# Keys turned by DMA instead of by TensorE and ScalarE in a gated linear attention loop, and one VectorE clip moved ahead of the score mask

## The chip, the cores and the metric

One Trainium2 chip, eight cores. Each core runs the same program on its own slice of tokens. The metric is the device time in microseconds of the slowest of the eight cores; a shorter time is better.

## The reference

Four sequences of 4096 tokens, model width 1024, eight heads of 128. The layer is a gated linear attention followed by a two-layer feed-forward net with ternary weights, each with a residual and a layer norm:

```python
q = _l2norm((x @ Wq).reshape(Bb, Tt, H, DK))
k = _l2norm((x @ Wk).reshape(Bb, Tt, H, DK))
v = (x @ Wv).reshape(Bb, Tt, H, DV)
alpha = jax.nn.sigmoid(x @ Wg).reshape(Bb, Tt, H, DK)
def step(S, qkva):
    q_t, k_t, v_t, a_t = qkva
    S = a_t[..., None] * S + k_t[..., None] * v_t[:, :, None, :]
    o_t = jnp.einsum('bhkv,bhk->bhv', S, q_t)
    return (S, o_t)
...
x = _layernorm(x + attention(x) @ Wo)
x = _layernorm(x + bitlinear(gelu(bitlinear(x, w1, b1)), w2, b2))
```

`bitlinear` quantizes its input per row to integers of at most 127 and its weights to -1, 0 and 1 times their mean absolute value. The mean is over the whole matrix, so every weight is read once for the mean and once more to be made ternary.

## The kernel before

A core takes 2048 tokens of one sequence and 256 tokens ahead of them. The program has four stages.

1. **Start** (to about 105 us): x is loaded, V is computed for all tokens, and the first 20 pieces of the feed-forward weights (128x1024 float32, 512 KB each) are averaged on VectorE.
2. **The attention loop** (105 to 478 us), which the change touches. It is written out by hand. A unit `u` is one head (`u // 5`) and one stretch of tokens: the first unit of a head is the 256-token prefix (no queries and no outputs), the other four have 512 tokens, in four blocks of 128. There are 40 units. A turn `u` of the loop works on several units at once: gates of `u + 2`, keys, queries and norms of `u + 1`, scores, state and outputs of `u`.
3. **Output projection and first norm** of the first token tiles (478 to 552 us).
4. **The feed-forward loop** over 16 tiles of 128 tokens (552 to 1028 us).

Every engine walks through its own list of instructions in order; semaphores tie the lists together. The lists of one turn before the change:

- **TensorE (PE)**: `gate(u+2)`, `scores(u)`, `turn_keys(u)` (four transposes of the decayed keys KD into the PSUM tile ps_t), `key(u+1)`, `key_value(u)` (the products of KT and VS), `query(u+1)`, `norms(u+1)`, `outs(u)`.
- **ScalarE (ACT)**: `decays(u+1)` (L676, L677), `pair_decay(u+1)` (L688), `gate_log(u+2)` (L662, L665), `scale_w` of the turn's first ternary piece (L730), `key_turned(u)` (L707, the copy of ps_t into KT), `key_square(u+1)` (L694), `mean_a`, the other `scale_w`, `rnorm(u+1)` (L713, L715), `query_square(u+1)` (L700).
- **VectorE (DVE)**: `score_mask(u)` (L877), `scan(u+2)` (L851), the first `clip` (L949), `add_state` and `scale_state` of blocks 0 and 1 (L903, L914), `key_decay(u+1)` (L861, which writes KD), the same for blocks 2 and 3, `clamp(u+1)` (L885), `query_decay(u+1)` (L869), `out_scale(u)` (L923), the other clips, `mean_v` (L930).
- **GpSimd (POOL)**: `pair_product`, `scale_v`, `low_part`, and per head the loads of the three weight slices.
- **SyncE (SP)**: it loads the weight pieces into a ring of six buffers (L268, L270), each load held until the piece six places earlier has been consumed (for a ternary piece: clipped), and stores the outputs of a unit (L283). In the feed-forward loop it issues the DMA transposes (L273, L291, L298).

A ternary piece is scaled by ACT (`scale_w`) and clipped by DVE (`clip`). From turn 4 on a turn handles one or two ternary pieces (two or three from turn 21); the last piece scaled in a turn is clipped in the next one. The list `jobs` of DVE in turn `u` is therefore the last piece of turn `u - 1`, then the pieces of `u` but the last. Up to turn 20 the turns still average pieces as well.

Of the kernel before, what the change touches and what calls it, by code (L numbers as in the profile page):

```python
# [11 lines left out]
AF = mybir.ActivationFunctionType  # L12
# [4 lines left out]
def build_program(TW=2048, PFX=256):  # L17
# [7 lines left out]
    NU, NQ = H8 * UH, H8 * NSG  # L25
# [22 lines left out]
    with ExitStack() as ctx:  # L48
# [7 lines left out]
        below = e(nc.sbuf_tensor("below", [128, 2048], BF16))  # L56
# [12 lines left out]
        def sem(name):  # L69
            return e(nc.semaphore(name))  # L70
# [16 lines left out]
        gate_mm, gate_exp, gate_ln, gate_scan = sem("gate_mm"), sem("gate_exp"), sem("gate_ln"), sem("gate_scan")  # L87
        dec_e, dec_p, dec_x = sem("dec_e"), sem("dec_p"), sem("dec_x")

        key_mm, key_sq, key_dec, key_tr, key_tt = (sem("key_mm"), sem("key_sq"), sem("key_dec"),  # L90
                                                   sem("key_tr"), sem("key_tt"))
        val_rk = sem("val_rk")

        qry_mm, qry_sq, qry_lo, qry_dec = sem("qry_mm"), sem("qry_sq"), sem("qry_lo"), sem("qry_dec")
# [28 lines left out]
        def take16(n):  # L123
            bo[0] += n
            return work[:, bo[0] - n:bo[0]]
# [4 lines left out]
        WG, WK, WQ = [[wts[:, k * 3072 + i * 1024:k * 3072 + (i + 1) * 1024] for k in range(2)] for i in range(3)]  # L130
        GL, FS, EB = take32(520), take32(520), take32(1024)
        SQK, SQQ, SQL = take16(512), take32(512), take16(512)
        KD, KT, AM, TS = take16(512), take16(512), take16(512), take16(512)
        QD = [take16(512), take16(512)]
        VS = [take16(512), take16(512)]
        OST = [take16(512), take16(512)]
# [60 lines left out]
        ps_m = pt6[:, 512:1024].bitcast(F32)[:, 0:1]  # L197
        ps_g, ps_k, ps_q, ps_n, ps_s, ps_u = [b[:] for b in ps]
        ps_o = pt7[:].bitcast(F32)
        ps_t = pt6[:, 0:512]  # L200

# [1 line left out]
        def unit(u):  # L205
            h, s = divmod(u, UH)
            return h, s, (0 if s == 0 else PFX + (s - 1) * 512), (PFX if s == 0 else 512)

        def has_q(u):
            return u % UH > 0  # L210
# [36 lines left out]
        def _(sp):  # L247
# [28 lines left out]
            def load_x(t):  # L276
                sp.dma_start(out=XT[t % 2], in_=dxtm[t * 128:(t + 1) * 128, :]).then_inc(ld_xt[t % 2], 16)
# [44 lines left out]
            sp.wait_ge(qry_mm, NQ)  # L322
            sp.wait_ge(st_o[0], 8 * NQ - 16)
            sp.wait_ge(st_o[1], 8 * NQ - 16)
            load_x(0)
            load_x(1)
            load_o(0)
# [117 lines left out]
        def _(pe):  # L445
# [43 lines left out]
                                   start=(c == 0), stop=(c == DC - 1))  # L489
                mm.then_inc(qry_mm)  # L490

            def turn_keys(u):
                pe.wait_ge(key_dec, u + 1)
                if u:
                    pe.wait_ge(key_tt, u)
                if u == F1 + 1 or u == F2 + 1:
                    pe.wait_ge(m_lim, 1 if u == F1 + 1 else 2)
                for p in range(unit(u)[3] // 128):
                    tr = pe.transpose(ps_t[:, p * 128:(p + 1) * 128], KD[:, p * 128:(p + 1) * 128], c_iden[:])
                tr.then_inc(key_tr)  # L500

            def scores(u):
                m = qn(u)
                pe.wait_ge(qry_dec, m + 1)
# [25 lines left out]
                mm.then_inc(nrm_mm)  # L530

            def key_value(u):
                pe.wait_ge(key_tt, u + 1)
                pe.wait_ge(val_rk, u + 1)
                if u:
                    pe.wait_ge(st_add, pn(u))
                for p in range(unit(u)[3] // 128):
                    ps_ = slice(p * 128, (p + 1) * 128)
                    mm = pe.matmul(ps_u[:, ps_], KT[:, ps_], VS[u % 2][:, ps_], start=True, stop=True)  # L539
                mm.then_inc(kv_mm)  # L540

            def outs(u):
# [19 lines left out]
            for u in range(-2, NU):  # L562
                if u + 2 < NU:
                    gate(u + 2)
                if u >= 0 and has_q(u):
                    scores(u)
                if u >= 0:
                    turn_keys(u)
                if 0 <= u + 1 < NU:
                    key(u + 1)  # L570
                if u >= 0:
                    key_value(u)
                if 0 <= u + 1 < NU:
                    if has_q(u + 1):
                        query(u + 1)
                if u >= -1:
                    norms(u + 1)
                if u >= 0 and has_q(u):
                    outs(u)
                if u == F1 or u == F2:  # L580

                    wi = 0 if u == F1 else 1
                    pe.wait_ge(m_red, wi + 1)
                    pe.wait_ge(key_tt, u + 1)
                    pe.matmul(ps_m, c_onef[:], wmp[:, 64 + wi:65 + wi], start=True, stop=True,
                              skip_group_check=True).then_inc(m_bc)

# [36 lines left out]
            pe.wait_ge(gate_exp, NU)  # L624
            pe.wait_ge(key_sq, NU)
            pe.wait_ge(key_dec, NU)
            pe.wait_ge(key_tt, NU)
            pe.wait_ge(nrm_cl, NU + 1)
            pe.wait_ge(qry_sq, NQ)
            pe.wait_ge(qry_dec, NQ)  # L630
# [19 lines left out]
        def _(act):  # L650
# [45 lines left out]
            def query_square(u):  # L696
                m = qn(u)
                act.wait_ge(qry_dec, m + 1)
                act.wait_ge(nrm_mm, norms_read(u))
                act.activation(SQQ, ps_q[:, 0:512], AF.Square, bias=0.0, scale=1.0).then_inc(qry_sq)  # L700

            def key_turned(u):
                n = unit(u)[3]
                act.wait_ge(key_tr, u + 1)
                if u:
                    act.wait_ge(kv_mm, u)
                act.activation(KT[:, 0:n], ps_t[:, 0:n], AF.Copy, bias=0.0, scale=1.0).then_inc(key_tt)  # L707


            def rnorm(u):  # L710
# [22 lines left out]
            for u in range(-2, NU):  # L733
                jobs = tern_pieces(u)
                if 0 <= u + 1 < NU:
                    decays(u + 1)
                    pair_decay(u + 1)
                if u + 2 < NU:
                    gate_log(u + 2)
                if jobs:  # L740
                    scale_w(jobs[0])
                if u >= 0:
                    key_turned(u)
                if 0 <= u + 1 < NU:
                    key_square(u + 1)
                for i in mean_pieces(u):
                    if i in MEAN_A:
                        mean_a(i)
                for i in jobs[1:]:
                    scale_w(i)  # L750
                if u >= -1:
                    rnorm(u + 1)
                if 0 <= u + 1 < NU and has_q(u + 1):
                    query_square(u + 1)


            def z_square(t):
# [73 lines left out]
        def _(v):  # L831
# [22 lines left out]
            def key_decay(u):  # L854
                np_ = unit(u)[3] // 128
                v.wait_ge(key_sq, u + 1)
                v.wait_ge(dec_e, 2 * u + 2)
                if u:
                    v.wait_ge(key_tr, u)
                    v.wait_ge(sc_mm, qn(u))  # L860
                v.tensor_tensor(halves(KD)[:, 0:np_], halves(ps_k[:, 0:512])[:, 0:np_],  # L861
                                blocks(EB)[:, 0:np_, 0:3:2, :], ALU.mult).then_inc(key_dec)
# [74 lines left out]
            def limits(wi):  # L937

                v.wait_ge(m_bc, wi + 1)
                v.tensor_scalar(scp[:, wi:wi + 1], ps_m, 1.0 / (4096.0 * 1024.0), 1e-5, ALU.mult,  # L940
                                ALU.max).then_inc(m_lim)
                v.wait_ge(m_lim, wi + 1)
                v.tensor_scalar(scp[:, 2 + wi:3 + wi], scp[:, wi:wi + 1], 1.0 / 127.0, None, ALU.mult).then_inc(m_sc)
                v.reciprocal(scp[:, 20 + wi:21 + wi], scp[:, wi:wi + 1]).then_inc(m_sc)

            def clip(i):
                buf, _, _ = staged("tern", i)
                v.wait_ge(t_rd, i + 1)
                v.tensor_scalar(tern[:, i * 1024:(i + 1) * 1024], buf.bitcast(I32), 1.0, -1.0, ALU.min,  # L949
                                ALU.max, saturate=False).then_inc(t_ok)  # L950
# [5 lines left out]
            for u in range(-2, NU):  # L956
                jobs = tern_pieces(u - 1)[-1:] + tern_pieces(u)[:-1]
                if u == F1 or u == F2:
                    mean_sum(0 if u == F1 else 1)
                if u == F1 + 1 or u == F2 + 1:  # L960
                    limits(0 if u == F1 + 1 else 1)
                if u >= 0 and has_q(u):
                    score_mask(u)
                if u + 2 < NU:
                    scan(u + 2)
                for i in jobs[0:1]:
                    clip(i)
                if u >= 0:
                    for p in range(2):
                        add_state(u, p)  # L970
                        if has_q(u):
                            scale_state(u, p)
                if 0 <= u + 1 < NU:
                    key_decay(u + 1)
                if u >= 0 and has_q(u):
                    for p in range(2, 4):
                        add_state(u, p)
                        scale_state(u, p)
                if u >= -1:
                    clamp(u + 1)  # L980
                if 0 <= u + 1 < NU and has_q(u + 1):
                    query_decay(u + 1)
                if u >= 0 and has_q(u):
                    out_scale(u)
                for i in jobs[1:]:
                    clip(i)
                for i in mean_pieces(u):
                    if i in MEAN_V:
                        mean_v(i)
# [254 lines left out]
```

## Time and profile before

| | |
|---|---|
| time, median of 3 runs | 1028.5 us (1027.71 to 1029.7) |
| the profiled execution's own time | 1030.26 us |
| its span on the slowest core (core 3) | 1028.7 us |
| spans of the eight cores | 1014.2 to 1028.7 us |
| PE busy | 852.4 us (83%) |
| DVE busy | 734.1 us (71%) |
| ACT busy | 502.5 us (49%) |
| POOL busy | 159.4 us (15%) |

The span runs from the first to the last instruction of a core. Busy shares are means over stages with different limits: PE is busy nearly all of the time in the feed-forward loop, and about three quarters in the attention loop. Where an engine's row ends in brackets, they hold its idle time before that instruction and what ended it.

### The profile page before, as it was taken

To read this page: it belongs to the slowest core of one execution; us is meant where nothing else is said; L and a number is where in the kernel's file an instruction comes from. 1 tells how busy PE (TensorE), PEld (TensorE's weight loads), DVE (VectorE), ACT (ScalarE), POOL (GpSimd) and SP (SyncE) were. 2 spreads that over 40 slices of the span, in tenths; PEclk is the share of its full clock that TensorE was granted. 3 is DMA by queue.
4 is the path that set the end of the run, shared out by engine and by line. 5 is a ranking of instruction groups with operands and counts; after the bars stand their busy time and mean duration, and the time that the engine had idled before them with its cause. 6 is when DMAs were issued, how large, how long until landed. Compare 5 with 4: busy or idle time off the path is not lost.

```text
span 1028.7 us, 16901 instructions; the slowest of 8 cores (1014.2 to 1028.7 us)
## 1 busy us (share of the span) xinstructions
PE 852.4 (83%) x4692; PEld 397.5 (39%) x4692; DVE 734.1 (71%) x1453; ACT 502.5 (49%) x842; POOL 159.4 (15%) x196
## 2 busy tenths in 40 slices
PE   2994876777677777772398999999999999999996
PEld 0442343343334343331133444444444444444442
DVE  0035775776669686784368888889888888888882
ACT  0332866677667676671134453453453553443441
POOL 4000231323232333221100000000000000000000
PEclk9998888899899899996689999999999999999998
DMA  9999876688686747439513244245253254332142
GB/s 137 153 252 311 257 176 166 200 207 180 191 182 206 169 116 160 141 99 208 119 41 64 63 101 93 58 96 99 66 103 83 61 103 84 81 72 43 42 87 77
DMA packets 175404, 132.39 MB, mean 129 GB/s; under 512 B 146256, under 2 KB 153552, under 8 KB 175184
## 3 DMA queue, kind: packets, MB, share of 16 engines
q1 hardware_dynamic: 142032, 116.09, 43.0%
q0 software_dynamic: 33280, 15.21, 12.9%
q8 instruction: 41, 0.67, 0.3%
q14 instruction: 51, 0.42, 0.1%
HBM read 108.72 MB, written 12.58 MB: 118 GB/s over the span
## 4 chain that ended last, share of the span: by engine, by line
PE 56%; DMA 13%; issue 12%; DVE 8%; ACT 8%; DVEq 1%; POOL 1%; ACTq 1%; SPq 0%; POOLq 0%
PE pt L613 22%; PE ps L604 21%; DMA stg<-w1t 7%; PE ps L594 5%; PE ps L467 4%; DMA xT<-xdm 4%; DVE work L903 2%; PE ps L488 2%; ACT work L707 2%; ACT stg L730 2%; ACT work L662 2%; DMA xT<-od 1%; DVE work L914 1%; PE ps L539 1%; ACT work L677 1%
## 5 line engine op out<-in xcount | busy, mean ns | idle before, releaser
L604 PE MATMUL ps<-tern,xT 128*128 128x512 fp8e4 x1024 | 230.1, 384 | 18.0 <-DMA xT<-xT 11.6
L604 PEld LDWEIGHTS ps<-tern,xT 128*128 128x128 bf16 x1024 | 100.9, 99 | 142.8 <-issue 25.3
L613 PE MATMUL pt<-tern,vt 128*128 128x512 fp8e4 x512 | 111.8, 379 | 0.0
L442 POOL TENSOR_TENSOR work<-work,stg 128x1024 f32<-128x1024 f32 x16 | 38.0, 2374 | 453.1 <-DVE work L1040 453.1
L1058 DVE SCALAR_TENSOR_TENSOR vt<-ps,scp,stg 128x512 f32<-128x512 f32 x128 | 89.6, 741 | 17.3 <-PE ps L604 16.9
L930 DVE TENSOR_REDUCE wmp<-stg 128x1 f32<-128x1024 f32 x35 | 42.5, 1216 | 75.5 <-DMA stg<-w1t 75.5
L467 PE MATMUL ps<-xT,wts 128*128 128x512 bf16 (+1 forms) x320 | 81.3, 404 | 1.7 <-ACT vt L653 0.9
L455 PE MATMUL ps<-tern,xT 128*128 128x512 bf16 x288 | 65.8, 392 | 19.2 <-DMA xT<-xdm 16.8
L773 ACT ACTIVATE vt<-vt 128x1024 f32<-128x1024 f32 x64 | 66.1, 1053 | 31.7 <-DVE vt L1058 31.5
L418 POOL TENSOR_TENSOR work<-vt,work 128x512 bf16<-128x512 bf16 (+1 forms) x40 | 39.2, 980 | 255.0 <-ACT work L715 255.0
L1064 DVE TENSOR_REDUCE sct<-vt 128x1 f32<-128x1024 f32 x64 | 77.4, 1211 | 1.5 <-ACT vt L773 1.2
L851 DVE TENSOR_TENSOR_SCAN work<-below,work 128x520 f32<-128x520 f32 (+1 forms) x40 | 45.3, 1132 | 46.0 <-ACT work L665 46.0
L730 ACT ACTIVATE stg<-stg,scp 128x1024 int32<-128x1024 f32 x64 | 72.6, 1138 | 10.2 <-DMA stg<-w1t 10.2
L594 PE MATMUL ps<-xT 128*128 128x512 bf16 x256 | 59.8, 388 | 20.6 <-DMA xT<-od 19.1
L613 PEld LDWEIGHTS pt<-tern,vt 128*128 128x128 bf16 x512 | 50.1, 98 | 60.4
L477 PE MATMUL ps<-xT,wts 128*128 128x512 bf16 (+1 forms) x320 | 71.5, 367 | 0.0
L759 ACT ACTIVATE wts<-work 128x1024 f32<-128x1024 f32 x16 | 16.9, 1057 | 110.7 <-DVE work L1005 110.7
L539 PE MATMUL ps<-work 128*128 128x128 bf16 x144 | 15.0, 224 | 64.2 <-ACT work L707 64.1
L903 DVE SCALAR_TENSOR_TENSOR work<-work,ps 128x128 f32<-128x128 f32 x136 | 46.5, 342 | 27.9 <-PE ps L539 27.0
L488 PE MATMUL ps<-xT,wts 128*128 128x512 bf16 x256 | 65.2, 401 | 0.0
L786 ACT ACTIVATE vt<-vt 128x2048 bf16<-128x2048 f32 x32 | 61.1, 1910 | 4.6
L613 PE MATMUL pt<-tern,xT 128*128 128x512 fp8e4 x256 | 58.2, 387 | 2.1 <-DVE work L1116 2.1
(125 smaller groups left out, 1343.2 us busy)
## 6 DMA issues: line engine op xcount, KB each, us to landing
stg<-w1t SPq DMA_DIRECT2D x64, 512.0 KB, 7.8
stg<-w2t SPq DMA_DIRECT2D x64, 512.0 KB, 4.4
wts<-xtm SPq DMA_DIRECT2D x16, 512.0 KB, 3.8
xT<-xdm POOLq DMA_DIRECT2D x4, 1024.0 KB, 34.1
od<-work SPq DMA_DIRECT2D x32, 128.0 KB, 4.6
out<-work SPq DMA_DIRECT2D x8, 512.0 KB, 2.9
out<-stg SPq DMA_DIRECT2D x8, 512.0 KB, 2.9
tern<-wv POOLq DMA_DIRECT2D x2, 1024.0 KB, 15.2
```

The source lines that it names most:

```text
L455: mm = pe.matmul(ps[half][:, 0:512], xres[c][:, t * 128:(t + 1) * 128], WVf[:, c * 1024 + half * 512:c * 1024 + half * 512 + 512], start=( ...
L467: mm = pe.matmul(ps_g[:, 0:n], WG[h % 2][:, c * 128:(c + 1) * 128], xres[c][:, t0:t0 + n], start=(c == 0), stop=(c == DC - 1))
L477: mm = pe.matmul(ps_k[:, 0:n], WK[h % 2][:, c * 128:(c + 1) * 128], xres[c][:, t0:t0 + n], start=(c == 0), stop=(c == DC - 1))
L488: mm = pe.matmul(ps_q[:, 0:n], WQ[h % 2][:, c * 128:(c + 1) * 128], xres[c][:, t0:t0 + n], start=(c == 0), stop=(c == DC - 1))
L594: mm = pe.matmul(ps[4 + half][:, 0:512], OTL[t % 2][:, h8 * 128:(h8 + 1) * 128], WO[h8][:, half * 512:half * 512 + 512], start=(h8 == 0), ...
L604: mm = pe.matmul(ps[s % 4][:, 0:512], N1T[t % 2][:, c * 128:(c + 1) * 128], tern[:, c * 4096 + s * 512:c * 4096 + (s + 1) * 512], start=(c ...
L613: mm = pe.matmul(ps_z[half], N2F[t % 2][bb][:, c2 % 8 * 128:(c2 % 8 + 1) * 128], tern[:, 32768 + c2 * 1024 + half * 512:32768 + c2 * 1024 ...
L730: act.activation(buf.bitcast(I32), buf, AF.Copy, bias=0.0, scale=scp[:, 20 + wi:21 + wi]).then_inc(t_rd)
L773: act.activation(HID[:, qq * 1024:(qq + 1) * 1024], HID[:, qq * 1024:(qq + 1) * 1024], AF.Gelu, bias=0.0, scale=1.0).then_inc(f_ge)
L903: v.scalar_tensor_tensor(new, old, PX[u % 2][:, p:p + 1], ps_u[:, p * 128:(p + 1) * 128], ALU.mult, ALU.add).then_inc(st_add)
L1058: v.scalar_tensor_tensor(HID[:, s * 512:(s + 1) * 512], ps[s % 4][:, 0:512], scp[:, 4 + t:5 + t], B1B[:, s * 512:(s + 1) * 512], ALU.mult, ...
L1064: v.tensor_reduce(hcol(t, 4 + qq), HID[:, qq * 1024:(qq + 1) * 1024], AX.X, ALU.max, apply_absolute_value=True).then_inc(f_dve)
```

## The change

The four PE transposes and the ACT copy of a unit's keys go. In their place ACT issues one DMA transpose from KD to KT (two KT buffers now, one of them in a free part of the tile `below`), one turn earlier in the list: in turn `u`, for unit `u + 1`, between `rnorm(u+1)` and `query_square(u+1)`. `key_value(u)` waits for the landing of that transfer, and so does DVE's `key_decay(u+1)`, which overwrites KD. The first clip of a turn goes from behind `scan(u+2)` to ahead of `score_mask(u)`. SP waits for all key transposes before it issues its own.

```diff
-        KD, KT, AM, TS = take16(512), take16(512), take16(512), take16(512)
+        KD, AM, TS = take16(512), take16(512), take16(512)
+        KT = [take16(512), below[:, 1040:1552]]
...
-            def turn_keys(u):
-                pe.wait_ge(key_dec, u + 1)
-                if u:
-                    pe.wait_ge(key_tt, u)
...
-                for p in range(unit(u)[3] // 128):
-                    tr = pe.transpose(ps_t[:, p * 128:(p + 1) * 128], KD[:, p * 128:(p + 1) * 128], c_iden[:])
-                tr.then_inc(key_tr)
...
             def key_value(u):
-                pe.wait_ge(key_tt, u + 1)
+                pe.wait_ge(key_tt[u % 2], 16 * (u // 2 + 1))
...
-            def key_turned(u):
+            def turn_keys(u):
+
                 n = unit(u)[3]
-                act.wait_ge(key_tr, u + 1)
-                if u:
-                    act.wait_ge(kv_mm, u)
-                act.activation(KT[:, 0:n], ps_t[:, 0:n], AF.Copy, bias=0.0, scale=1.0).then_inc(key_tt)
+                act.wait_ge(key_dec, u + 1)
+                if u >= 2:
+                    act.wait_ge(kv_mm, u - 1)
+                act.dma_start_transpose(out=KT[u % 2][:, 0:n].rearrange("p (c n) -> p c n", n=128), in_=KD[:, 0:n]
+                                       ).then_inc(key_tt[u % 2], 16)
...
-                if u >= 0:
-                    key_turned(u)
...
-                if 0 <= u + 1 < NU and has_q(u + 1):
-                    query_square(u + 1)
+                if 0 <= u + 1 < NU:
+                    turn_keys(u + 1)
+                    if has_q(u + 1):
+                        query_square(u + 1)
...
+                for i in jobs[0:1]:
+                    clip(i)
                 if u >= 0 and has_q(u):
                     score_mask(u)
                 if u + 2 < NU:
                     scan(u + 2)
-                for i in jobs[0:1]:
-                    clip(i)
```

Turn 32 (a full unit in the middle of a head, two ternary pieces) shows the three lists. ScalarE before, from `pair_decay(33)` to `query_square(33)`:

```order
L688 ACTIVATE work<-work 128x8
L662 ACTIVATE work<-ps 128x4x128
L665 ACTIVATE work<-work 128x4x128
L730 ACTIVATE stg<-stg,scp 128x1024
L707 ACTIVATE work<-pt 128x512
L694 ACTIVATE work<-ps 128x512
L730 ACTIVATE stg<-stg,scp 128x1024
L713 ACTIVATE work<-work 128x8
L715 ACTIVATE work<-work,cstv 128x8
L700 ACTIVATE work<-ps 128x512
```

ScalarE after, the same stretch (lines have moved by 10 to 13):

```order
L676 ACTIVATE work<-work 128x8
L650 ACTIVATE work<-ps 128x4x128
L653 ACTIVATE work<-work 128x4x128
L720 ACTIVATE stg<-stg,scp 128x1024
L682 ACTIVATE work<-ps 128x512
L720 ACTIVATE stg<-stg,scp 128x1024
L703 ACTIVATE work<-work 128x8
L705 ACTIVATE work<-work,cstv 128x8
L696 DMA_TRANSPOSE below<-work 128x4x128
L688 ACTIVATE work<-ps 128x512
```

The copy between the two scalings is gone, and a DMA issue stands between the norms and `query_square`. VectorE before, from `out_scale(31)` to the first states of turn 32:

```order
L923 TENSOR_TENSOR work<-pt,work 128x512
L949 TENSOR_SCALAR tern<-stg 128x1024
L877 TENSOR_TENSOR work<-ps,c_tri 128x512
L851 SCALAR_TENSOR_TENSOR work<-below,work 128x520
L949 TENSOR_SCALAR tern<-stg 128x1024
L903 SCALAR_TENSOR_TENSOR work<-work,ps 128x128
L914 TENSOR_SCALAR work<-work 128x128
```

VectorE after (the scan is listed here as SCALAR_TENSOR_TENSOR, in the trace as TENSOR_TENSOR_SCAN):

```order
L913 TENSOR_TENSOR work<-pt,work 128x512
L939 TENSOR_SCALAR tern<-stg 128x1024 x2
L867 TENSOR_TENSOR work<-ps,c_tri 128x512
L841 SCALAR_TENSOR_TENSOR work<-below,work 128x520
L893 SCALAR_TENSOR_TENSOR work<-work,ps 128x128
L904 TENSOR_SCALAR work<-work 128x128
```

The clip that stood between the scan (L851 before, L841 after) and the first `add_state` now follows the last clip of the turn before, so that `add_state` stands right behind the scan.

## Rows read from the trace of the kernel before

**Rows 1.** Windows by stage: length, busy time (instructions) per engine, PE clock, DMA share, GB/s.

```profile
core 3: us, PE busy (x) PEld busy (x) DVE busy (x) ACT busy (x) POOL busy (x), PEclk, DMA share, GB/s
...
142.00:250.00 108.00, 78.48 (x566) 39.02 (x564) 73.79 (x156) 72.16 (x147) 31.45 (x48) 0.89 0.73 184
...
305.00:478.00 173.00, 127.18 (x990) 64.77 (x988) 131.70 (x281) 114.12 (x220) 53.99 (x75) 0.93 0.63 148
...
552.00:1028.00 476.00, 466.21 (x2144) 210.25 (x2144) 400.72 (x779) 206.12 (x265) 32.80 (x14) 0.99 0.36 78
```

**Rows 2.** Chain that ended last, one turn: start us, us, engine and line.

```profile
405.30 0.17 DVE work L885
...
409.06 0.93 ACT stg L730
410.10 0.59 ACT work L707
...
414.32 0.17 DVE work L885
```

**Rows 3.** Waits from 105 to 478 us: total us, times, longest us.

```profile
PE ps L539 <- ACT work L707: 64.1, 36, 7.2
DVE work L851 <- ACT work L665: 46.0, 36, 3.3
DVE work L903 <- PE ps L539: 27.0, 27, 5.9
...
ACT stg L730 <- DMA stg<-w1t: 10.2, 3, 5.2
```

**Rows 4.** Timeline of ACT in turn 32: start us, us, what.

```profile
405.85 0.30 ACT L715 ACTIVATE work<-work,cstv 128x8 f32<-128x8 f32 x1
406.20 0.60 ACT L700 ACTIVATE work<-ps 128x512 f32<-128x512 f32 x1
...
410.57 0.59 ACT L694 ACTIVATE work<-ps 128x512 bf16<-128x512 f32 x1
```

**Rows 5.** Timeline of DVE in the same turn.

```profile
405.37 0.68 DVE L869 TENSOR_TENSOR work<-ps,work 128x512 bf16<-128x512 f32 x1
...
408.06 0.69 DVE L877 TENSOR_TENSOR work<-ps,c_tri 128x512 bf16<-128x512 f32 x1
409.39 1.24 DVE L851 TENSOR_TENSOR_SCAN work<-below,work 128x520 f32<-128x520 f32 x1 [0.63 <-ACT work L665]
410.55 0.67 DVE L949 TENSOR_SCALAR tern<-stg 128x1024 fp8e4<-128x1024 int32 x1
411.66 0.35 DVE L903 SCALAR_TENSOR_TENSOR work<-work,ps 128x128 f32<-128x128 f32 x1 [0.44 <-PE ps L539]
...
412.69 0.68 DVE L861 TENSOR_TENSOR work<-ps,work 128x512 bf16<-128x512 f32 x1
```

**Rows 6.** Timeline of PE in the same turn.

```profile
405.65 1.89 PE L467 MATMUL ps<-xT,wts 128*128 128x512 bf16 x8
...
408.05 1.89 PE L477 MATMUL ps<-xT,wts 128*128 128x512 bf16 x8
411.03 0.38 PE L539 MATMUL ps<-work 128*128 128x128 bf16 x4 [1.09 <-ACT work L707]
```

**Rows 7.** Timeline of DVE around a prefix unit (turn 25).

```profile
346.52 1.24 DVE L851 TENSOR_TENSOR_SCAN work<-below,work 128x520 f32<-128x520 f32 x1 [3.33 <-ACT work L665]
...
348.46 0.29 DVE L901 COPY work<-ps 128x128 f32<-128x128 f32 x1
...
350.48 0.16 DVE L885 TENSOR_SCALAR work<-ps 128x4 f32<-128x4 f32 x1 [0.62 <-PE ps L528]
```

**Rows 8.** Transposes of 128x1024 bf16 in the feed-forward loop, L291: issue, ns min/median/max.

```profile
L291 SPq DMA_TRANSPOSE xT<-xT x16: 1217/1217/1224, 511.8 to 962.3; - x16
```

**Rows 9.** The same size at L298: from issue to landing.

```profile
DMA to landing us min/median/max: 3.1/3.2/5.5
```

**Rows 10.** Plain transfers of 128 KB in the attention loop, L283: issue and landing.

```profile
L283 SPq DMA_DIRECT2D od<-work x32: 372/395/1555, 125.4 to 491.5; - x32
...
DMA to landing us min/median/max: 2.3/4.6/12.0
```

**Rows 11.** Plain loads of 512 KB, L270: issue, ns min/median/max.

```profile
L270 SPq DMA_DIRECT2D stg<-w2t x64: 327/328/1574, 113.7 to 452.9; - x64
```

**Rows 12.** The PE transposes that go, L499, and what they waited for.

```profile
L499 PE MATMUL pt<-c_iden,work x144: 216/219/314, 108.8 to 468.5; 128*128 128x128 bf16 x144
...
  DVE scp L940: 2.3, 2
```

More of the change, by code:

```diff
@@ L88, in build_program @@
         dec_e, dec_p, dec_x = sem("dec_e"), sem("dec_p"), sem("dec_x")
-        key_mm, key_sq, key_dec, key_tr, key_tt = (sem("key_mm"), sem("key_sq"), sem("key_dec"),
-                                                   sem("key_tr"), sem("key_tt"))
+        key_mm, key_sq, key_dec, key_tt = sem("key_mm"), sem("key_sq"), sem("key_dec"), [sem("key_tt0"), sem("key_tt1")]
         val_rk = sem("val_rk")
@@ L199, in build_program @@
         ps_o = pt7[:].bitcast(F32)
-        ps_t = pt6[:, 0:512]
         def unit(u):
@@ L324, in _ @@
             sp.wait_ge(st_o[1], 8 * NQ - 16)
+            sp.wait_ge(key_tt[0], 8 * NU)
+            sp.wait_ge(key_tt[1], 8 * NU)
             load_x(0)
@@ L490, in query @@
                 mm.then_inc(qry_mm)
-            def turn_keys(u):
-                pe.wait_ge(key_dec, u + 1)
-                if u:
-                    pe.wait_ge(key_tt, u)
-                if u == F1 + 1 or u == F2 + 1:
-                    pe.wait_ge(m_lim, 1 if u == F1 + 1 else 2)
-                for p in range(unit(u)[3] // 128):
-                    tr = pe.transpose(ps_t[:, p * 128:(p + 1) * 128], KD[:, p * 128:(p + 1) * 128], c_iden[:])
-                tr.then_inc(key_tr)
             def scores(u):
@@ L538, in key_value @@
                     ps_ = slice(p * 128, (p + 1) * 128)
-                    mm = pe.matmul(ps_u[:, ps_], KT[:, ps_], VS[u % 2][:, ps_], start=True, stop=True)
+                    mm = pe.matmul(ps_u[:, ps_], KT[u % 2][:, ps_], VS[u % 2][:, ps_], start=True, stop=True)
                 mm.then_inc(kv_mm)
@@ L566, in _ @@
                     scores(u)
-                if u >= 0:
-                    turn_keys(u)
                 if 0 <= u + 1 < NU:
@@ L583, in _ @@
                     pe.wait_ge(m_red, wi + 1)
-                    pe.wait_ge(key_tt, u + 1)
                     pe.matmul(ps_m, c_onef[:], wmp[:, 64 + wi:65 + wi], start=True, stop=True,
@@ L626, in _ @@
             pe.wait_ge(key_dec, NU)
-            pe.wait_ge(key_tt, NU)
             pe.wait_ge(nrm_cl, NU + 1)
@@ L741, in _ @@
                     scale_w(jobs[0])
-                if u >= 0:
-                    key_turned(u)
                 if 0 <= u + 1 < NU:
@@ L858, in key_decay @@
                 if u:
-                    v.wait_ge(key_tr, u)
+                    v.wait_ge(key_tt[(u - 1) % 2], 16 * ((u - 1) // 2 + 1))
                     v.wait_ge(sc_mm, qn(u))
```

## The prediction

> **What bounds the kernel now.** I began with the windows by stage [rows 1]. In the feed-forward loop PE is busy 466.2 of 476 us, and the change leaves that loop alone. In the attention loop PE is busy 127.2 of 173 us, DVE 131.7, ACT 114.1: no engine is full, so the loop is a chain that passes from one to another, and only the wait that ends last counts.
>
> The chain of waits shows the ring. In turn 32 it runs from DVE's clamp L885 over ACT to the scaling L730, the key copy L707, PE's key-value product, and back to L885 9.02 us later (405.30 to 414.32) [rows 2]. The table of waits says how common that is: key-value waited for the copy L707 36 times in 40 turns, and 27 times DVE's state update L903 then waited for key-value, 27.0 us in all [rows 3].
>
> The timelines show what is late by how much. The scan starts at 409.39; the next instruction starts 1.16 us later at 410.55; it is the clip, which ends inside the wait; L903 comes at 411.66 [rows 5]. So with keys ready and no clip between, L903 could start at 410.55: 1.11 us sooner, of which 0.67 is the clip's. PE has nothing to add: `key` starts at 408.05 and takes 1.89, so it is done at 409.94, and only the copy, at 411.03, lets key-value go [rows 6].
>
> **What is removed.** The four transposes of a turn (0.2 us each, overlapping) stand in time that PE spends waiting anyway, so alone they are worth nothing [rows 12]. The copy L707 shows in the 1.11 us. ACT loses 0.47 us (410.10 to 410.57) behind the scaling, which moves `key_square` up; nothing waits for that, as key decay only starts at 412.69 [rows 2, 4, 5].
>
> **The ring without the copy.** From L700 to the scan's start: 409.39 - 406.20 = 3.19. Scan to L903: 1.16. L903 to clamp: 414.32 - 411.66 = 2.66. Clamp to L700: 406.20 - 405.30 = 0.90. Sum 7.91 us, against 9.02 [rows 2, 4, 5].
>
> **What is added: the issue on ACT.** It stands between L715 and L700, on the ring. No transpose of this size is in the trace. Upper bound: the 128x1024 transposes, 1.22 us of issue [rows 8]. Lower bound: a plain load, 0.33 [rows 11]. If the part above 0.33 goes by size, half of it gives 0.33 + 0.89/2 = 0.78, which I take, since it is a transpose like the former and half as large. L715 starts 0.55 us after the clamp; I let the issue start 0.15 later, beside L715's execution. L700 then comes at clamp + 0.70 + 0.78 = 1.48 instead of 0.90: +0.58 (bounds +0.13 and +1.02). The ring becomes 8.49 us (8.04 to 8.93): a clean full turn gains 0.53 (0.98 to 0.09).
>
> **The clip.** Moved ahead of the score mask it delays the mask and maybe the scan by up to 0.67. The cover is DVE's idle time ahead of the scan: 46.0 us over 36 turns, 1.28 on average, 0.63 in turn 32, to which the 0.58 of ACT's delay is added [rows 3, 5]. I cost it at nothing; without that cover it would cost 0.67 minus the gap. It also frees a staging buffer some 3 us earlier, so that SP's next load starts earlier; ACT waited only three times for a load, 10.2 us in all [rows 3]. I count no gain there.
>
> **The landing.** This is the wait that may replace the old one: key-value(u+1) waits for it, on PE `query`, `norms` and the next gate are queued behind, and DVE's L903 waits for key-value. L903 is wanted 3.19 + 1.16 = 4.35 after L700, key-value 0.63 before (411.03 to 411.66), so 3.72 after L700, which is 4.50 after the issue began. The ring through the DMA is: clamp to issue 0.70, landing L, about 0.1 to start, key-value to clamp 3.29 (411.03 to 414.32): L + 4.1 us. It passes 8.49 above L = 4.4 and the old 9.02 above L = 4.9. No transpose of 128 KB is in the trace. Below it: 2.3 us, the quickest plain 128 KB transfer; twice the size as a transpose lands in 3.1 to 3.2, at most 5.5; the plain 128 KB stores of this same loop, queued behind SP's loads, had 4.6 as their median and 12.0 at most [rows 9, 10]. The DMA engines are busy 0.73 of the time from 142 to 250 us and 0.63 from 305 to 478 [rows 1]. On its own queue a key transpose shares the engines but doesn't stand behind whole loads; I take 3.5 in the later half (hidden) and 4.6 in turns 5 to 21, where means and ternary pieces are both loaded (ring 8.7, 0.2 lost a turn).
>
> On this the Trainium skill speaks against the change. "VectorE: DVE Perf Modes", The three transpose paths, gives 390 ns for one 128x128 on TensorE and 1309 ns by the DMA crossbar, and its rules say to use TensorE where PSUM will do. Four blocks one after another would be an estimate of 5.2 us, a ring of 9.3 and a slower kernel. By the row eight blocks land in 3.2 us [rows 9], so they don't go singly, and the sum above stands without the page.
>
> **The other turns.** A prefix turn (turn 25) has its scan at 346.52 and its first state at 348.46: 0.78 later than 1.16 behind the scan; its clamp waited 0.62 more for PE's norms, which come after key-value and query [rows 7]. Gain 1.40 less a smaller issue (half the size, some 0.4): 1.0. A full turn in which PE runs at its lower clock is held by PE in the same way; one a head, also 1.0 (an analogy, not worked out from its own row). Heads 2 to 8 (35 turns): 7 x (3 x 0.53 + 1.0 + 1.0) = 25. Less the late landings: 17 x 0.2 = 4. The first four turns have no scaling ahead of the copy, so they gain nothing and pay some 0.5 each: 2. Sum: 19, rounded to 18. The profiled execution took 1030.3 us, so it would take 1012; the median of the runs is 1.8 lower: **1010.5 us**.
>
> **Rivals.**
> - *Issue cheap, loads earlier* (0.20): the issue takes 0.33 as a load's does, and the earlier clips shorten the 10.2 us of load stalls. 35 x 0.45 = 16 more: 995. For it: [rows 11]; against it: every transpose in the trace is issued in 1.2 us or more [rows 8].
> - *The issue takes what the copy gave* (0.07): 1.22 us whatever the size, with SP's issues in the way at times (up to 1.57 [rows 11]). Full turns at 8.93 to 9.3, only the prefix turns gain, first turns and late landings take it back: 1027 to 1030. "Perfetto Trace Analysis", DMA Instruction — HWDGE, says that the two sequencers which issue through the hardware generator lock it for exclusive use; no row here shows two of them at it.
> - *Late landings, slower* (0.18): the transposes interleave with loads and land like SP's stores. Decided at L = 4.9. At 5.5 (the slowest transpose seen at L298 [rows 9]) the ring is 9.6, and 35 x 0.6 = 21: 1050; in half of the turns, 1039. For it: the median of 4.6 and the DMA share of 0.73 [rows 1, 10]; against it: SP's stores wait in line behind loads, and loads pause in a turn.
> - *Mine* (0.55): 1003 to 1020.
>
> **How the numbers follow.** Forecast and first rival are faster, 0.75; within 0.2% (2 us, about what a measurement of this kernel can tell from no change) 0.07; slower 0.18. The range reaches down to the cheap issue, 995, and up to 1034, which takes in the no-gain case and the milder part of late landings; about 0.1 is left out on the slow side and less below.
>
> **What will show it.** Right: no wait of key-value for ACT; L903 (L893 after) directly behind the scan; a clean full turn of 8.3 to 8.7 us from clamp to clamp; the issue on ACT 0.7 to 0.9 us; landings of 128 KB at 3 to 4 us in the later half and waits of key-value for DMA only before turn 22; the feed-forward loop as before. Wrong: an issue near 1.2 us; landings above 4.9 us in most turns; score mask or scan held by the clip; a longer wait of ACT for staged pieces; more of the attention loop at PE's lower clock.

## The result: 4.3% slower

The changed kernel takes 1071.9 us (median of four, 1070.9 to 1075.3) against 1028.1 us: ratio 1.0429, 95% interval 1.0402 to 1.0456. The forecast was 1010.5 us and the range ended at 1034. The profiled execution took 1072.45 us, with a span of 1070.9 us on core 7. Some executions of any kernel run slowed as a whole, with one half of the chip at a lower clock; all ratios in this document are of the executions that are not slowed, which leaves two of run 6's.

The windows by stage of the changed kernel (columns as in [rows 1]; the attention loop now ends near 520 us, so the later stages are read 42 us later):

```profile
142.00:250.00 108.00, 73.04 (x493) 35.80 (x491) 67.83 (x144) 60.19 (x123) 28.80 (x43) 0.82 0.83 185
...
305.00:478.00 173.00, 124.46 (x845) 62.14 (x842) 118.64 (x255) 99.68 (x193) 47.95 (x69) 0.83 0.69 160
...
594.00:1070.00 476.00, 466.26 (x2144) 210.35 (x2144) 400.91 (x779) 206.12 (x265) 32.79 (x14) 0.99 0.36 79
```

The feed-forward loop is as it was: 466.3 of 476 us busy [rows 1]. All of the loss is in the attention loop; behind it some 4 us come back, as the output projection waits 14.8 us for its first input where it waited 19.1. The clock that PE was granted in the attention loop fell from 0.89 and 0.93 to 0.82 and 0.83 of full speed. The table of waits (105 to 520 us) answers [rows 3]:

```profile
DVE work L893 <- PE ps L531: 56.6, 10, 8.8
DVE work L841 <- ACT work L653: 56.2, 38, 3.8
PE ps L531 <- DMA below<-work: 44.6, 8, 10.8
PE ps L531 <- DMA work<-work: 43.2, 8, 10.9
ACT work L688 <- issue: 40.7, 32, 1.9
...
ACT stg L720 <- DMA stg<-w1t: 0.5, 1, 0.5
```

Key-value (L531) no longer waits for ACT; it waits for the landing of the transposed keys, 16 times and 87.8 us. The state update waited 27.0 us for key-value before and waits 56.6 now, in 10 places instead of 27. So few waits are long. The timeline shows which; the bracket holds PE's idle time ahead and what ended it (three of the eight long ones):

```profile
181.58 0.59 PE L531 MATMUL ps<-work 128*128 128x128 bf16 x4 [10.91 <-DMA work<-work]
...
439.26 0.58 PE L531 MATMUL ps<-work,below 128*128 128x128 bf16 x4 [8.30 <-DMA below<-work]
...
516.80 0.58 PE L531 MATMUL ps<-work,below 128*128 128x128 bf16 x4 [10.33 <-DMA below<-work]
```

They are the first unit of the loop, the first full unit of heads 2 to 7, and the last unit of all (8.3 to 10.9 us each). In the last turn of a head GpSimd issues the loads of three weight slices, for the head after the next one. In the case of the wait at 439 us (start, length, what):

```profile
421.78 1.06 POOL L375 DMA_DIRECT2D wts<-wg  x1
422.84 0.97 POOL L377 DMA_DIRECT2D wts<-wk  x1
423.80 0.88 POOL L379 DMA_DIRECT2D wts<-wq  x1
```

and behind them on ACT, on SP and on PE:

```profile
428.22 1.56 ACTq L696 DMA_TRANSPOSE below<-work  x1
```

```profile
428.97 1.77 SPq L269 DMA_DIRECT2D stg<-w2t  x2
```

```profile
429.06 1.90 PE L479 MATMUL ps<-xT,wts 128*128 128x512 bf16 x8
439.26 0.58 PE L531 MATMUL ps<-work,below 128*128 128x128 bf16 x4 [8.30 <-DMA below<-work]
439.64 3.62 PE L490 MATMUL ps<-xT,wts 128*128 128x512 bf16 x8
```

In the six heads the key transpose is issued 4 to 6 us after the last of three 256 KB loads, and SP issues two or three pieces of 512 KB within some 3 us of it. Here the transpose lands 10.7 us after its own issue. What the DMA engines moved from its issue to key-value's start (queue: packets, MB, share of 16 engines; q1 is read as SP's, q0 as GpSimd's, and q10, which the kernel before does not have, as ACT's):

```profile
q1 hardware_dynamic: 907, 1.50, 57.1%
q0 software_dynamic: 2122, 0.53, 48.8%
q10 hardware_dynamic: 544, 0.13, 7.0%
```

So the transpose of 0.13 MB stands among the packets of two engines. Over the six heads SP's part is 49 to 78% and GpSimd's 37 to 57%. The first wait of the loop has SP's packets alone (98.1%, none of GpSimd's), the last one mostly those of GpSimd's load of Wo (78.6%).

After standing idle for 8.3 us PE runs its next eight matmuls in 3.62 us instead of 1.89; its granted clock is 0.50 from 439.26 to 443.30 us, the level of 1.2 GHz, and 1.00 again from 443.85. The norms stand behind these matmuls and the clamp waits for them: it comes 4.53 us after key-value, where it came 3.29 after it in turn 32 of the kernel before.

Turn 32, answering to [rows 4] and [rows 5]. ACT:

```profile
444.05 0.21 ACT L703 ACTIVATE work<-work 128x8 f32<-128x8 f32 x1 [8.61 <-DVE work L875]
444.35 0.30 ACT L705 ACTIVATE work<-work,cstv 128x8 f32<-128x8 f32 x1
444.48 1.19 ACTq L696 DMA_TRANSPOSE work<-work  x1
445.82 0.60 ACT L688 ACTIVATE work<-ps 128x512 f32<-128x512 f32 x1 [1.17 <-issue]
```

DVE:

```profile
443.79 0.17 DVE L875 TENSOR_SCALAR work<-ps 128x8 f32<-128x8 f32 x1 [0.96 <-PE ps L520]
...
449.01 1.24 DVE L841 TENSOR_TENSOR_SCAN work<-below,work 128x520 f32<-128x520 f32 x1 [1.31 <-ACT work L653]
450.17 0.32 DVE L893 SCALAR_TENSOR_TENSOR work<-work,ps 128x128 f32<-128x128 f32 x1
...
452.80 0.16 DVE L875 TENSOR_SCALAR work<-ps 128x8 f32<-128x8 f32 x1
```

The state update stands right behind the scan, as forecast; but query_square (L688) comes 2.03 us after the clamp, where it came 0.90 after it, and the turn takes 9.01 us, where it took 9.02. Turn 32 stands for only one turn a head, the third column of the table below: the fourth and fifth, which the forecast took to be alike, already took 8.6 to 8.9 us before the change in most heads, and the fourth takes 8.3 to 8.6 now in seven heads of eight.

The issue and the landing of all forty (ns min/median/max; us min/median/max):

```profile
L696 ACTq DMA_TRANSPOSE work<-work x20: 1169/1194/1962, 109.9 to 497.2; - x20
L696 ACTq DMA_TRANSPOSE below<-work x20: 1169/1192/1663, 123.6 to 505.8; - x20
...
DMA to landing us min/median/max: 2.3/3.2/13.4
```

The start of every clamp (L885 before, L875 after) cuts the loop into 40 turns. Their lengths in us, by head; the columns are the turns from the clamp of the head's first, second, ... unit to the next:

| head | before | after |
|---|---|---|
| 1 | 7.3, 8.3, 8.0, 8.2, 8.6 | **16.3**, 9.0, 9.1, 10.0, 8.2 |
| 2 | 9.5, 15.7, 9.1, 8.7, 8.7 | 7.8, **19.1**, 9.0, 8.3, 8.9 |
| 3 | 9.5, 9.5, 9.4, 8.6, 8.6 | 8.8, **18.4**, 9.0, 8.3, 8.1 |
| 4 | 9.3, 15.1, 9.1, 8.6, 8.9 | 7.9, **18.1**, 9.0, 8.4, 8.2 |
| 5 | 9.3, 9.4, 9.6, 8.6, 8.6 | 8.0, **18.9**, 9.1, 8.4, 9.0 |
| 6 | 9.6, 10.0, 9.1, 8.6, 8.7 | 7.2, **17.1**, 9.0, 8.3, 8.6 |
| 7 | 9.2, 9.1, 9.0, 8.6, 8.6 | 7.5, **16.2**, 9.0, 8.4, 8.2 |
| 8 | 9.5, 9.1, 9.0, 7.8, 6.3 | 8.2, 9.8, 9.0, 8.6, **14.6** |

Sum before 366.6 us, after 413.0: 46.4 more. The eight bold turns hold 56.4 us more; the other 32 together some 10 less.

### The profile page after: what moved, and what is told of

It reads as the page before. It is cut to its first block, busy times and chain, and to the rows that moved or that the text cites. A ratio compares the mean times of both kernels' runs of the same rounds, so it can differ in the third digit from the quotient of the medians.

```text
span 1070.9 us, 16530 instructions; the slowest of 8 cores (1057.8 to 1070.9 us)
## 1 busy us (share of the span) xinstructions
PE 862.6 (81%) x4548; PEld 399.0 (37%) x4548; DVE 734.4 (69%) x1453; ACT 484.3 (45%) x802; POOL 160.9 (15%) x196
## 4 chain that ended last, share of the span: by engine, by line
PE 52%; DMA 20%; issue 9%; DVE 8%; ACT 6%; ACTq 3%; DVEq 1%; POOL 1%; SPq 0%; POOLq 0%
PE pt L602 21%; PE ps L593 20%; DMA work<-work 5%; PE ps L583 5%; DMA below<-work 5%; DMA stg<-w1t 4%; DMA xT<-xdm 4%; PE ps L490 3%; PE ps L469 3%; DVE work L893 2%; ACTq L696 2%; ACT work L653 1%; ACT work L650 1%; DMA xT<-od 1%; DVE work L904 1%
## 5 line engine op out<-in xcount | busy, mean ns | idle before, releaser
L1048 DVE SCALAR_TENSOR_TENSOR vt<-ps,scp,stg 128x512 f32<-128x512 f32 x128 | 89.6, 741 | 17.3 <-PE ps L593 16.9
L469 PE MATMUL ps<-xT,wts 128*128 128x512 bf16 (+1 forms) x320 | 87.0, 426 | 1.7 <-ACT vt L641 0.9
L893 DVE SCALAR_TENSOR_TENSOR work<-work,ps 128x128 f32<-128x128 f32 x136 | 46.0, 338 | 57.7 <-PE ps L531 56.6
L841 DVE TENSOR_TENSOR_SCAN work<-below,work 128x520 f32<-128x520 f32 (+1 forms) x40 | 45.3, 1133 | 56.2 <-ACT work L653 56.2
L457 PE MATMUL ps<-tern,xT 128*128 128x512 bf16 x288 | 65.9, 392 | 20.6 <-DMA xT<-xdm 18.1
L479 PE MATMUL ps<-xT,wts 128*128 128x512 bf16 (+1 forms) x320 | 75.5, 382 | 0.0
L583 PE MATMUL ps<-xT 128*128 128x512 bf16 x256 | 59.8, 388 | 16.4 <-DMA xT<-od 14.8
L490 PE MATMUL ps<-xT,wts 128*128 128x512 bf16 x256 | 72.8, 435 | 0.0
L749 ACT ACTIVATE wts<-work 128x1024 f32<-128x1024 f32 x16 | 16.9, 1057 | 107.3 <-DVE work L995 107.3
L703 ACT ACTIVATE work<-work 128x8 f32<-128x8 f32 (+3 forms) x41 | 8.5, 207 | 114.3 <-DVE work L875 114.3
```

The costliest lines, as they stand in the source:

```text
L457: mm = pe.matmul(ps[half][:, 0:512], xres[c][:, t * 128:(t + 1) * 128], WVf[:, c * 1024 + half * 512:c * 1024 + half * 512 + 512], start=( ...
L469: mm = pe.matmul(ps_g[:, 0:n], WG[h % 2][:, c * 128:(c + 1) * 128], xres[c][:, t0:t0 + n], start=(c == 0), stop=(c == DC - 1))
L479: mm = pe.matmul(ps_k[:, 0:n], WK[h % 2][:, c * 128:(c + 1) * 128], xres[c][:, t0:t0 + n], start=(c == 0), stop=(c == DC - 1))
L490: mm = pe.matmul(ps_q[:, 0:n], WQ[h % 2][:, c * 128:(c + 1) * 128], xres[c][:, t0:t0 + n], start=(c == 0), stop=(c == DC - 1))
L583: mm = pe.matmul(ps[4 + half][:, 0:512], OTL[t % 2][:, h8 * 128:(h8 + 1) * 128], WO[h8][:, half * 512:half * 512 + 512], start=(h8 == 0), ...
L893: v.scalar_tensor_tensor(new, old, PX[u % 2][:, p:p + 1], ps_u[:, p * 128:(p + 1) * 128], ALU.mult, ALU.add).then_inc(st_add)
```

## The experiments

All ratios are to the kernel before, on the same chip.

**1. The clip alone** on the kernel before: the diff's last two hunks and nothing else.

```diff
+                for i in jobs[0:1]:
+                    clip(i)
                 if u >= 0 and has_q(u):
                     score_mask(u)
                 if u + 2 < NU:
                     scan(u + 2)
-                for i in jobs[0:1]:
-                    clip(i)
```

> The kernel before with only the first clip of a turn moved ahead of the score mask; keys still turned by PE and copied by ACT. Theory (the late landings alone make the changed kernel slower): the state update still waits for the copy, so the clip's 0.67 us goes into a wait that is there anyway: 1026 to 1030 us. Rival (the clip holds up mask and scan): up to 0.67 us in some 35 turns, 1035 to 1050 us. A gain of more than 3 us would mean that the earlier free staging buffers shorten the 10.2 us that ACT waits for loads.

Measured: 1019.8 us against 1024.9, ratio 0.9946 (0.9925 to 0.9967): 0.5% faster. Two rows of its waits, to be held against [rows 3]:

```profile
DVE work L851 <- ACT work L665: 25.0, 18, 2.7
...
ACT stg L730 <- DMA stg<-w1t: 2.4, 2, 1.2
```

ACT's wait for staged pieces fell from 10.2 us to 2.4. The two turns of 15.7 and 15.1 us (heads 2 and 4 in the table) became 11.2 and 11.5; the clean turns stayed at 9.13, 8.59 and so on. So the clip is worth what it frees in the staging ring, and its place between scan and state update was worth nothing while key-value came late anyway. The mask did not hold anything up: the idle time ahead of the scan shrank from 46.0 to 25.0 us, which is where the clips went.

**2. The transposes alone**: the changed kernel with the first clip back behind the scan (the same hunk, reversed).

> The changed kernel with the first clip back behind the scan. Theory: the long waits for key transposes stay, eight of 8 to 11 us, and in clean turns the clip now stands between scan and state update on the ring: 0.6 us in some 25 turns, 1080 to 1090 us. If the clip's move was what cost time: below 1060 us.

Measured: 1079.7 us, ratio 1.0548 (1.0521 to 1.0576). The transposes are what costs; with them the clip's move is worth more (1.2%) than without (0.5%). In the third turn of a head it shows as expected: 9.6 us instead of 9.0.

**3 and 4. Without GpSimd's loads for the last six heads** (the code counts heads from 0, the table above from 1), on the changed kernel and on the kernel before. Both leave the loads out and compute these heads with the slices of the first two, so their results are not the layer's.

```diff
-                if u >= 0 and s == NSG and h + 2 < H8:
-                    load_w(h + 2)
...
-                    pe.wait_ge(ld_w[h % 2], 48 * (h // 2 + 1))
+                    pe.wait_ge(ld_w[h % 2], 48)
```

> The changed kernel without GpSimd's loads of the weight slices of heads 2 to 7 (these heads compute with the slices of heads 0 and 1; that work is left out). Theory (GpSimd's loads share the DMA engines with the first key transpose of each head and hold it up): six of the eight long waits of key-value for a transpose are gone, the first one and the last (Wo is still loaded) stay; six times 8 us less: 1020 to 1032 us. Rival (SyncE's loads of staged pieces hold it up): the waits stay, 1065 to 1072 us. Rival (PE's lower clock, 0.83 against 0.93, has a cause of its own): waits gone but clock stays low, 1045 to 1060 us.

> The kernel before without GpSimd's loads of the slices of heads 2 to 7 (left out as in the run beside it), to show what these loads cost when keys don't go through DMA. Theory: hardly anything, as PE and ACT turn the keys without the DMA engines: 1022 to 1029 us. Rival (the loads slow the staged pieces too, and this is what is seen): 1010 or less.

Measured: the changed kernel 1040.9 us, ratio 1.0164 (1.014 to 1.0188), so 2.65 points less than with the loads; the kernel before 1017.5, ratio 0.9927 (0.9909 to 0.9945), 0.7 less. The loads cost the changed kernel some 27 us and the other 7, so they account for 1.9 of the 4.3 points between the two kernels. Both expectations missed: run 4 gained more than its theory had and less than its rival, and in run 3 the long waits became shorter, not absent, so that 2.4 points stay between the two. The turn that was 16 to 19 us is now 10.3 to 16.1. One of those waits, and the last one of all, on PE:

```profile
405.32 0.59 PE L529 MATMUL ps<-work,below 128*128 128x128 bf16 x4 [3.15 <-DMA below<-work]
...
484.34 0.58 PE L529 MATMUL ps<-work,below 128*128 128x128 bf16 x4 [12.54 <-DMA below<-work]
```

and what was issued ahead of the first, by ACT and by SP:

```profile
399.17 1.21 ACTq L694 DMA_TRANSPOSE below<-work  x1
```

```profile
400.03 1.77 SPq L269 DMA_DIRECT2D stg<-w2t  x2
```

Here no load of GpSimd is in flight; SP issues two 512 KB pieces 0.9 us after the transpose, which lands 5.8 us after its issue. In a prefix turn DVE has no score mask, mask product or output to scale, so its clips, and with them SP's loads, come sooner relative to ACT's issue. The first full unit of a head is thus hit from two sides, as the packets at 439 us say too, and my rival for this run (SP's loads) holds part of the loss. No run holds SP's loads back, so their part is read from traces alone. The wait at 484 us is the last unit, beside GpSimd's load of Wo, which this kernel keeps.

**5. Issue ahead of the norms** on the changed kernel.

```diff
+                if 0 <= u + 1 < NU:
+                    turn_keys(u + 1)
                 if u >= -1:
                     rnorm(u + 1)
-                if 0 <= u + 1 < NU:
-                    turn_keys(u + 1)
-                    if has_q(u + 1):
-                        query_square(u + 1)
+                if 0 <= u + 1 < NU and has_q(u + 1):
+                    query_square(u + 1)
```

> The changed kernel with the DMA issue ahead of rnorm(u+1) instead of behind it: ACT sits idle there waiting for the clamp, so the 1.19 us of issue should go into that idle time, and each transpose starts about 1 us sooner. Theory (in clean turns the issue on the ring eats the gain: clamp to clamp 9.01 us as before): clean full turns of 8.1 to 8.4 us, 15 to 25 us less than the changed kernel (1047 to 1057 us where that takes 1072), the long waits at the heads' first full units stay. Rival (PE or DVE holds the ring at 9 us whatever ACT does): less than 5 us of gain.

Measured: 1059.9 us, ratio 1.0349 (1.0311 to 1.0387): 0.8 points better than the changed kernel, half of the least that I had expected. ACT in a clean turn:

```profile
448.83 1.19 ACTq L696 DMA_TRANSPOSE work<-work  x1
450.12 0.21 ACT L703 ACTIVATE work<-work 128x8 f32<-128x8 f32 x1 [1.83 <-DVE work L875]
450.43 0.30 ACT L705 ACTIVATE work<-work,cstv 128x8 f32<-128x8 f32 x1
450.63 0.58 ACT L688 ACTIVATE work<-ps 128x512 f32<-128x512 f32 x1
```

The issue now lies in ACT's idle time. Of the turns that took 9.0 (the third of a head) five of eight take 8.0 to 8.5 and three 8.9 to 9.5; the fourth ones take 7.7 to 9.2 and 8.4 on average, as before. So at most about one turn a head was held by the issue; the others are held elsewhere, which this run doesn't name.

**6 to 8. GpSimd's loads spread** over three turns, each right behind `scale_v`: on the changed kernel, on run 5's, and on the kernel before.

```diff
-                if u >= 0 and s == NSG and h + 2 < H8:
-                    load_w(h + 2)
+                h, i = divmod(u - NSG, UH)
+                if u >= NSG and i < 3 and h + 2 < H8:
+                    load_part(h + 2, i)
```

> The changed kernel with GpSimd's three loads per head in three successive turns, each right behind scale_v, instead of all three in one turn. Theory (the landing is late because some 17 us of GpSimd's packets lie ahead of and between the transpose's): the long waits of heads 2 to 7 fall from 8 to 11 us to under 4: 1035 to 1050 us. Rival (any such load holds a transpose up by as much, now in three turns a head): 1070 us or more.

> Both edits on the changed kernel: issue ahead of rnorm and the head loads spread over three turns. Theory: the gains add up, as one is in clean turns and the other at the heads' starts: 1012 to 1030 us, that is about level with the kernel before or up to 1% faster; left over are the waits for the first transpose (beside GpSimd's first loads) and the last (beside Wo's). Rival (landings collide with SyncE's loads as well, which no spreading of GpSimd's helps): 1035 us or more.

> The kernel before with the head loads spread in the same way; keys still turned by PE. Leaving these loads out was worth 0.7%; spreading them can give at most that: 1018 to 1025 us where the kernel before takes 1025. If spreading alone gives more than 1%, the other runs' gain isn't about key transposes.

Measured: ratio 1.0196 (1.0172 to 1.0221) on the changed kernel, 1.009 (1.007 to 1.011) with the early issue, 0.9959 (0.9942 to 0.9975) on the kernel before. Spreading takes 2.3 points off the changed kernel and 0.4 off the one before: again 1.9 points of the difference. In run 6 the first full units of the second and fourth head still take 16.9 and 16.2 us, with waits of 8.7 and 7.9 us for the landing, so the waits did not all fall under 4 us as expected. Run 7 took 1033.4 us where at most 1030 was expected. Waits for landings in run 7:

```profile
PE ps L528 <- DMA below<-work: 23.8, 7, 11.6
...
PE ps L528 <- DMA work<-work: 20.5, 5, 7.5
```

87.8 us have become 44.3.

**9. Clip and spread loads** on the kernel before, without any DMA transposes (the diffs of runs 1 and 8).

> The kernel before with the clip's move and with GpSimd's head loads spread over three turns; no DMA transposes. Alone these two gave 0.5% and 0.4%. If they help at different places: 1013 to 1017 us where the kernel before takes 1025 (ratio 0.987 to 0.992). If both only take away the same load stalls: 0.994 to 0.996.

Measured: 1020.4 us against 1026.2, ratio 0.9947 (0.993 to 0.9964): no more than the clip alone. The two don't add, so the second case of the expectation holds.

**10. Wo's load held** until the last key transpose has landed, on run 7's kernel.

```diff
+            pool.wait_ge(key_tt[0], 8 * NU)
+            pool.wait_ge(key_tt[1], 8 * NU)
+            pool.dma_start(out=x3[:, :, 0:1024], in_=dwo.rearrange("(h p) n -> p h n", p=128)
+                           ).then_inc(ld_wo, 16)
```

> Early issue and spread loads, and GpSimd's load of Wo held until the last key transpose has landed. Theory: the last transpose no longer stands behind Wo's packets, its wait of 11.6 us falls under 3, and Wo still lands before the first projection needs it: 6 to 10 us less than without (ratio to before 1.000 to 1.003 instead of 1.009). Rival (Wo becomes late and the projection waits for it): no gain or a loss.

Measured: 1032.8 us, ratio 1.0071 (1.0046 to 1.0096), not told apart from run 7. Its waits:

```profile
PE ps L529 <- DMA work<-work: 25.1, 8, 6.9
PE ps L581 <- DMA xT<-od: 21.6, 1, 21.6
...
PE ps L529 <- DMA below<-work: 13.2, 4, 7.9
```

The wait of 11.6 us at the last unit is gone, as the collision has it. The projection, which waited 19.0 us for the transposed outputs in run 7, waits 21.6 us for them here and starts no sooner (495.97 us, against 495.22). Wo, issued at 470.70 us, takes 23.9 us to land, so it is there only 1.4 us ahead of that start. A gain is not shown.

**11. Ten of forty units by PE**, on run 7's kernel: the first, the last, and the first full unit of each head.

```diff
+        BY_PE = [0, NU - 1] + [u for u in range(NU) if u % UH == 1]
...
+                if u in BY_PE:
+                    pe_turn(u)
...
+                if u in BY_PE:
+                    key_turned(u)
...
-                    turn_keys(u + 1)
+                if 0 <= u + 1 < NU and u + 1 not in BY_PE:
+                    turn_keys(u + 1)
```

> Early issue and spread loads, but the first unit, the last unit and the first full unit of each head (ten of 40) are turned by PE and copied by ACT as before the change; the other 30 by DMA. Theory (the loss sits in these landings): the waits for landings fall from 44 us to under 15, and the clean turns keep their 8.4 us: ratio to before 0.980 to 0.993. Rival (landings beside SyncE's loads and PE's lower clock cost it whatever the unit): 1.000 or more.

Measured: 1014.8 us against 1026.2, ratio 0.989 (0.987 to 0.9909): **1.1% faster than the kernel before**, and 0.6% faster than run 9, the same without any DMA transposes (intervals apart). Its waits for landings:

```profile
PE ps L551 <- DMA work<-work: 6.5, 5, 2.0
PE ps L551 <- DMA below<-work: 3.3, 2, 2.3
```

**12. The same ten units by PE in the changed kernel as it is**, with its late issue and bunched loads.

> The changed kernel, issue and GpSimd loads as the change has them, but with the first unit, the last unit and the first full unit of each head turned by PE and copied by ACT. Theory (these ten landings are the loss, and the issue between the norms and query_square only takes back what the missing copy gave): ratio to before 0.992 to 1.003. Rival (the issue of 1.19 us on ACT's part of the ring costs time in the other turns too): 1.010 or more.

Measured: 1023.2 us against 1029.4, ratio 0.993 (0.991 to 0.9949). Ten units are the difference between 1.0429 and 0.993. And since the clip alone gives 0.9946, the other thirty DMA transposes with their issue on the ring are worth nothing that is measured. Two things take back what the missing copy gave, the issue (the third turns still take 9.0 us) and 22.7 us of waits for landings that are left among the thirty; this run doesn't part them.

## Why the prediction was wrong

**The ring without the copy: right in its parts.** Scan to state update 1.16 us, query_square to scan 3.19, update to clamp 2.63: all as worked out, and nothing stands between scan and update any more. But the ring of turn 32 was entered for three turns a head, and only one of them had its length.

**The issue: mis-sized.** The term said 0.78 us for half the size; it measured 1.19 for 128x512 and hardly less (1.17 at best) for the 256-column units. It doesn't go by size between these two and the 1.22 of the transposes twice as large [rows 8]. It cost the ring 1.13 us (clamp to query_square 2.03 instead of 0.90) where +0.58 was forecast, and so the clean turn gained 0.01 us and not 0.53. The upper bound (+1.02) was nearly right, and the rival "the issue takes what the copy gave" had it for these turns; run 12 agrees with it over the loop, though late landings have a part there too.

**The prefix turns** were forecast to gain 1.0 and gained 0.7 to 2.4 (9.5 to 7.8, 9.3 to 7.9, 9.6 to 7.2). With the rest, 32 turns gained some 10 us. The forecast's terms for them come to 14 to 17, its sum of 19 without the 2 to 5 that it gave to the eight others.

**The landing: the step that failed.** Its median, 3.2 us, is better than either value I took (3.5 and 4.6), and landing + 4.1 us was near as the length of a late turn: a landing of 10.7 us gives 14.8, and the turn took 16.2, 1.2 us of the rest being PE's lower clock. The fault was to take a landing as a level, one for each half of the loop, spread over 17 turns at 0.2 us each. It is a matter of which turn: eight landings took 9.1 to 13.4 us and key-value waited 8.3 to 10.9 us for each; these eight turns hold 56.4 us, where the term had 4 us in all. Six of them repeat with the head. The trace of the kernel before could have told: its list of DMA issues gives 8.8, 9.8 and 15.3 us to the landing of the three slices of a head, so other transfers were slow at that place already. I had weighed the loads of SP against the transposes and never laid GpSimd's loads beside them. My rival for the slow side had the right threshold and a price for a ring lengthened everywhere (1050, 1039 in half of the turns), which was too small for waits of 10 us.

What the runs show of the cause: the landings of ten units are the whole loss (run 12: 1.0429 becomes 0.993). The loads of the head slices account for 1.9 of the 4.3 points, by runs 3 and 4 and again by runs 6 and 8: 2.3 to 2.7 points on the changed kernel less 0.4 to 0.7 on the other. That is a little under half. Wo's load holds the last transpose (run 10). SP's loads of staged pieces take part in the six heads and stand alone at the first wait, by the packets; no run measures their price. PE's lower clock adds 0.7 to 1.3 us to each of the six turns, some 7 us (an estimate: key-value to clamp took 4.0 to 4.6 us there, where it took 3.29 in turn 32 before).

**The clip** was costed at nothing and gave 5 us (run 1). What moved with it are the earlier staged loads, which I had put only into a rival. The cover was there: neither mask nor scan was late.

**The rule that was set aside.** The Trainium skill ("VectorE: DVE Perf Modes", Rules for kernel authors) sends a 128x128 transpose to TensorE where PSUM will do. The measurement bears this out for ten of the forty units; for the other thirty TensorE is neither better nor worse with the issue where the change has it (run 12 against run 1), and 0.6% slower with the issue in idle time and the loads spread (run 9 against run 11). The figure of 1309 ns that the Trainium skill gives for one block by DMA ("VectorE: DVE Perf Modes", The three transpose paths) doesn't add up over four, which would be 5.2 us, an estimate: the median landing here is 3.2 us, and 32 of the 40 have four blocks.

## What to carry to other kernels

When work moves from an engine onto DMA, list every transfer that any queue has in flight at that point of each period, GpSimd's rare bulk loads above all: a median to landing hides the one in five that is waited for some 10 us, and that one sets the loop. Price the issue of a DMA transpose on a compute engine as a fixed cost on that engine's list (1.2 us here, whatever the size), and put it where the engine is idle. And keep the old path for the few units that collide: ten of forty by PE and the rest by DMA, with the issue in idle time and the loads spread, beat both kernels. Before one turn of a loop is taken for its neighbours, read the length of every turn: here the sum made of a 9.0 us turn was applied to two others that took 8.6.

## What the runs showed of the hardware

- Issuing a DMA transpose took ACT at least 1.17 us whether for 128x256 or 128x512 (median of all forty 1.19), and SP 1.22 for 128x1024; in a few cases up to 1.96 on ACT.
- At its quickest a transpose of 128 KB or less landed 2.3 us after its issue; among the packets of GpSimd's and SP's loads, in the first full unit of six heads, it took 10.7 to 13.4.
- After PE had stood idle for 8.3 us, 8 matmuls of 512 columns took 3.62 us instead of 1.89, at a granted clock of 0.50 (1.2 GHz).
